# Linear attention scores: factors multiplied in plain float32 instead of as three products of rounded parts

## The diff under test

The float32 factors are no longer rounded and no rest is taken. VectorE writes them straight into the tiles that TensorE reads as keys (`base_f`, `level_k`, `cross_k`) or that the DMA spreads (`base_f`, `level_q`), and one float32 matmul stands where three float32r matmuls stood. ScalarE's `factor_round`, GpSimd's `factor_rests` and `query_rest` and VectorE's `query_rest` are gone; the block layouts are half as large, and so are their clearing and the copies into them. Since there is no second copy of the factors, VectorE waits for the former element's copies and score matmuls before it overwrites them. All tiles but `level_x` now lie in the low memory region.

```diff
-        base_k = Split(dead_early, "base_k", [P, KT, T])
-        level_k = Split(dead_early, "level_k", [P, INNER, N])
-        base_q = dead_early("base_q", [P, 2, KT, T], F32R)
-        level_q = dead_early("level_q", [P, 5, 2, KT, P], F32R)
-        base_x = dead_early("base_x", [P, 2, KT, HT, T], F32R)
-        level_x = dead_early("level_x", [P, 5, 2, KT, HT, P], F32R)
+        level_k = sb("level_k", [P, INNER, N])
+        cross_k = sb("cross_k", [P, N // 2])
+        level_q = sb("level_q", [P, 5, N // 2])
+        base_x = sb("base_x", [P, KT, HT, T])
+        level_x = high.tensor("level_x", [P, 5, KT, HT, P])
...
             def spread_heads(n):
...
-                    sp.wait_ge(query_lo, n * 4 + (1, 2, 4)[piece] + 1)
-                    if piece == 1:
-                        sp.wait_ge(query_lo_pool, n * 2 + 3)
+                    sp.wait_ge(chain, chained(n, ("base3", f"Q{LEVELS[2]}", f"Q{LEVELS[4]}")[piece]))
...
-            factor_rests(0, 0)
-            query_rest(0, 1)
-            query_rest(0, 2)
-            for m in range(1, 6):
-                factor_rests(0, m)
...
-                    for part_k, part_q in ((0, 0), (0, 1), (1, 0)):
-                        first, last = (part_k, part_q) == (0, 0), part_k == 1
-                        if kind == "base":
-                            mm = nc.tensor.matmul(to, part_of(base_k, part_k)[:, c, b * P:b * P + P],
-                                                  base_x[:, part_q, c, :, b * P:b * P + P], start=first, stop=last,
-                                                  skip_group_check=True)
+                    if kind == "base":
+                        mm = nc.tensor.matmul(to, base_f[:, 0, c * T + b * P:c * T + b * P + P], base_x[:, c, :, b * P:b * P + P],
+                                              start=True, stop=True, skip_group_check=True)
...
-                for m in range(6):
-                    factor_round(i + 1, m)
-                    if m == 2:
-                        output_round(i)
-                    if m == 3:
-                        value_round(i + 1)
-                    if m == 4 and i + 2 < B:
-                        round_x(i + 2)
+                output_round(i)
+                value_round(i + 1)
+                if i + 2 < B:
+                    round_x(i + 2)
...
-                ve.wait_ge(fac_lo, n * 6 + 1)
+                ve.wait_ge(spread[0], n * SPREADS + 1)
+                if n > 0:
+                    ve.wait_ge(use_ready, (n - 1) * NU + BASE_DONE + 1)
...
                 for m, h in enumerate(LEVELS):
+                    if m == 2 and n > 0:
+                        ve.wait_ge(use_ready, (n - 1) * NU + KT * PER_C + 1)
+                    if m in (0, 3):
+                        ve.wait_ge(spread[1 + m // 3], n * SPREADS + 1)
...
-                    if m == 0:
-                        query_rest(n, 0)
```

More of the change, by code:

```diff
@@ L140, in linear_attention_pass @@
     NC = len(CHAIN)
-    FACTORS = ["base3"] + [f"Q{h}" for h in LEVELS]
     NU = len(USES)
@@ L152, in sem @@
             return sems.enter_context(nc.semaphore("g_" + name))
-        def dead_early(name, shape, dt=F32):
-            return high.tensor(name, shape, dt)
         low = Region(nc, "g_", shared.start, shared.middle)
-        high = Region(nc, "g_", shared.middle, shared.end)
+        high = Region(nc, "g_", following.late_weights, shared.late)
         names = ["wf", "wq", "wi", "wo"]
@@ L169, in linear_attention_pass @@
         xT = Split(sb, "xT", [P, KT, T])
[L170 to L174, removed]
-        R = a
-        base_f = dead_early("base_f", [P, 2, N])
-        level_f = dead_early("level_f", [P, 5, 2, N // 2])
-        base_k = Split(dead_early, "base_k", [P, KT, T])
-        level_k = Split(dead_early, "level_k", [P, INNER, N])
-        cross_k = Split(dead_early, "cross_k", [P, KT, P])
-        base_q = dead_early("base_q", [P, 2, KT, T], F32R)
-        level_q = dead_early("level_q", [P, 5, 2, KT, P], F32R)
-        base_x = dead_early("base_x", [P, 2, KT, HT, T], F32R)
-        level_x = dead_early("level_x", [P, 5, 2, KT, HT, P], F32R)
+        a = sb("a", [P, N])
+        k = sb("k", [P, N])
+        q = sb("q", [P, N])
+        C = sb("C", [P, N])
+        Dx = sb("Dx", [P, N])
+        R = a
+        base_f = sb("base_f", [P, 2, N])
+        level_k = sb("level_k", [P, INNER, N])
[3 more added lines that the diff above has]
+        level_x = high.tensor("level_x", [P, 5, KT, HT, P])
         V = sb("V", [P, TT, KT, HT, DK])
@@ L213, in linear_attention_pass @@
         d_reset = sem("d_reset"); chain = sem("chain"); tail_chain = sem("tail_chain")
-        fac_hi = sem("fac_hi"); fac_lo = sem("fac_lo"); spread = [sem("spread_base"), sem("spread_low"), sem("spread_high")]
+        spread = [sem("spread_base"), sem("spread_low"), sem("spread_high")]
         use_ready = sem("use_ready"); merged = sem("merged"); cross_read = sem("cross_read"); high_read = sem("high_read")
-        query_lo = sem("query_lo"); query_lo_pool = sem("query_lo_pool"); scales_made = sem("scales_made")
+        scales_made = sem("scales_made")
         o_ps = sem("o_ps"); o_hi = sem("o_hi"); o_lo = sem("o_lo"); sq_made = sem("sq_made")
@@ L222, in linear_attention_pass @@
                    q_made, v_made, k_made, d_reset, chain, tail_chain, cross_read, high_read,
-                   query_lo, query_lo_pool, scales_made, fac_hi, fac_lo,
+                   scales_made,
                    *spread, use_ready, o_ps, o_hi, o_lo, sq_made, msq_made, rms_made, z_made,
@@ L236, in half, with keys_of @@
             return t.rearrange("p (n two h) -> p n two h", two=2, h=h)[:, :, which, :]
[L238 to L247, removed]
+        def keys_of(n):
+            if n == INNER:
+                return cross_k[:].rearrange("p (n h) -> p n h", h=LEVELS[n])
+            return half(level_k[:, n], LEVELS[n], 0)
         def element(t, n):
@@ L296, in spread_heads @@
                         if piece == 0:
-                            src, dst = base_q[rows], base_x[rows, :, :, j, :]
-                            src = src.rearrange("p s k t -> p (s k) t")
-                            dst = dst.rearrange("p s k t -> p (s k) t")
-                        else:
[L301 to L304, removed]
+                            src, dst = base_f[rows, 1].rearrange("p (k t) -> p k t", k=KT), base_x[rows, :, j, :]
+                        else:
+                            src, dst = level_q[rows, lo - 1:hi - 1], level_x[rows, lo - 1:hi - 1, :, j, :]
+                            src = src.rearrange("p n (k t) -> p (n k) t", k=KT)
+                            dst = dst.rearrange("p n k t -> p (n k) t")
+                        sp.dma_start(dst, src).then_inc(spread[piece], 16)
             def residual(n):
@@ L375, in keys @@
                 nc.gpsimd.tensor_scalar(k[:], a[:], -1.0, 1.0, ALU.mult, ALU.add).then_inc(k_made, 1)
-            def factor_rests(n, m):
-                pool.wait_ge(fac_hi, n * 6 + m + 2)
-                if m == 0:
[L381 to L392, removed]
             def power(n, made, out, src, done):
@@ L407, in _ @@
             keys(0)
-            for t in (level_k.hi, level_k.lo):
-                nc.gpsimd.memset(t[:].bitcast(F32), 0.0).then_inc(level_k_zero, 1)
-            nc.gpsimd.memset(base_x[:].bitcast(F32), 0.0).then_inc(base_x_zero, 1)
-            factor_rests(0, 0)
-            query_rest(0, 1)
-            query_rest(0, 2)
-            for m in range(1, 6):
-                factor_rests(0, m)
+            nc.gpsimd.memset(level_k[:], 0.0).then_inc(level_k_zero, 1)
+            nc.gpsimd.memset(base_x[:], 0.0).then_inc(base_x_zero, 1)
             for i in range(B - 1):
@@ L418, in _ @@
                 keys(i + 1)
[L419 to L423, removed]
                 power(i, msq_made, rms, msq, rms_made)
@@ L491, in scores @@
                         pe.wait_ge(spread[0], n * SPREADS + SPREADS + 1)
-                        pe.wait_ge(fac_lo, n * 6 + 2)
+                        pe.wait_ge(chain, chained(n, "base3"))
                     if u == 2:
                         pe.wait_ge(spread[1], n * SPREADS + SPREADS + 1)
-                        pe.wait_ge(fac_lo, n * 6 + 4)
+                        pe.wait_ge(chain, chained(n, f"K{LEVELS[2]}"))
                     if u == 4:
                         pe.wait_ge(spread[2], n * SPREADS + SPREADS + 1)
-                        pe.wait_ge(fac_lo, n * 6 + 6)
@@ L499, in scores @@
-                    if u == 6:
-                        pe.wait_ge(fac_lo, n * 6 + 7)
-                    for part_k, part_q in ((0, 0), (0, 1), (1, 0)):
-                        first, last = (part_k, part_q) == (0, 0), part_k == 1
-                        if kind == "base":
-                            mm = nc.tensor.matmul(to, part_of(base_k, part_k)[:, c, b * P:b * P + P],
-                                                  base_x[:, part_q, c, :, b * P:b * P + P], start=first, stop=last,
```

(47 more changed lines are left out.)

## What the kernel has to compute

```python
q = x @ Wq; q = q * sigmoid(q)
f = x @ Wf; k = 1 - sigmoid(f); g = log_sigmoid(f)
v = x @ Wi                      # all split into 8 heads of 32
def step(S, inp):               # over 256 tokens
    qt, kt, vt, gt = inp
    S = exp(gt)[..., None] * S + kt[..., None] * vt[..., None, :]
    return S, einsum('bhk,bhkv->bhv', qt * scale, S)
o = rms_norm(o) * g_weight
x = layernorm(x + o @ Wo)
```

## The kernel as it stood

| | |
|---|---|
| time, median of 3 runs | 550.09 us (549.89 to 552.89) |
| profiled execution, its own time | 551.61 us |
| span of its slowest core | 549.9 us |
| busy in the span: TensorE | 416.4 us (76%) |
| VectorE | 375.7 us (68%) |
| ScalarE | 250.2 us (46%) |
| GpSimd | 215.4 us (39%) |
| element cycle, 68 to 95 us: VectorE busy | 23.55 of 27.00 us |
| the same: TensorE busy | 22.27 of 27.00 us, mean granted clock 0.88 |
| 122 to 142 us: VectorE, TensorE, GpSimd busy | 17.82, 8.39, 8.80 of 20.00 us |
| 142 to 153 us (last scores): TensorE, VectorE busy | 11.00, 5.36 of 11.00 us, clock 0.81 |

### Its profile

How to read it: one execution, slowest core, us unless ns; L and a number is a source line. 1 busy time by engine, 2 the same in 40 slices (tenths; PEclk the granted TensorE clock), 3 DMA queues, 4 the chain that set the end, 5 groups by cost and what they waited for, 6 DMA issues and landing times.

```text
span 549.9 us, 8955 instructions; the slowest of 8 cores (541.5 to 549.9 us)
## 1 busy us (share of the span) xinstructions
PE 416.4 (76%) x2938; PEld 341.6 (62%) x2938; DVE 375.7 (68%) x873; ACT 250.2 (46%) x629; POOL 215.4 (39%) x315
## 2 busy tenths in 40 slices
PE   3228486694628999999899989997663899999910
PEld 3118385584618877987698769874642677777710
DVE  2995989899515676488938893888988545533335
ACT  7432424344234687348624852586821133333303
POOL 4541341415102455024523451346674555444212
PEclk9757879697766999999999999998876899999975
DMA  6526151522574200110011001199221221211042
GB/s 183 158 47 126 39 98 57 116 59 52 120 220 171 63 1 1 42 36 6 20 60 39 2 5 37 38 282 336 69 77 39 69 69 50 58 58 51 23 148 82
DMA packets 42616, 44.07 MB, mean 80 GB/s; under 512 B 4963, under 2 KB 37989, under 8 KB 42569
## 3 DMA queue, kind: packets, MB, share of 16 engines
q1 hardware_dynamic: 39596, 36.13, 24.3%
q0 software_dynamic: 2976, 7.38, 4.2%
HBM read 25.60 MB, written 11.47 MB: 67 GB/s over the span
## 4 chain that ended last, share of the span: by engine, by line
PE 45%; DVE 20%; ACT 4%; DMA 3%; issue 2%; POOL 1%; SPq 1%; DVEq 0%; ACTq 0%; POOLq 0%
PE c_ring L68 5%; PE c_ring L69 5%; PE c_ring L70 5%; PE c_score L1295 4%; PE c_ring L1330 3%; PE e_yps L68 3%; PE c_ring L1318 3%; PE e_hps L68 2%; PE e_yps L70 2%; PE e_yps L69 2%; DVE c_top L1576 2%; PE e_tps L2214 2%; PE e_hps L70 2%; DVE e_w_lo L2040 2%; PE e_hps L69 2%
## 5 line engine op out<-in xcount | busy, mean ns | idle before, releaser
L1212 POOL TENSOR_SCALAR c_E<-c_E,c_recip 128x256 f32<-128x256 f32 x128 | 58.9, 478 | 66.0 <-DVE c_recip L1582 66.0
L1490 ACT ACTIVATE c_E<-c_score,c_bias 128x256 f32<-128x256 f32 x128 | 59.0, 483 | 0.0
L2139 POOL DMA_INDIRECT expert_shares<-e_y_sb,e_xb x23 | 24.6, 1070 | 47.6 <-DVE e_y_sb L2338 46.3
L1318 PE MATMUL c_ring<-s_ident,c_E 128*128 128x128 f32 x256 | 36.8, 284 | 6.3 <-POOL c_E L1212 4.8
L1576 DVE TENSOR_REDUCE c_top<-c_score 128x4 f32<-128x1024 f32 x32 | 39.0, 1220 | 3.4 <-PE c_score L1295 3.1
L2330 DVE TENSOR_TENSOR e_hT_lo<-e_tps,e_hT_hi 128x512 fp32r<-128x512 f32 x23 | 15.9, 690 | 35.3 <-ACT e_hT_hi L2287 35.3
L1318 PEld LDWEIGHTS c_ring<-s_ident,c_E 128*128 128x128 f32 x256 | 28.6, 144 | 15.9 <-POOL c_E L1212 10.8
L1330 PE MATMUL c_ring<-c_PT,c_V 128*64 128x256 f32 x256 | 34.5, 396 | 0.4 <-DVE c_PT L1559 0.4
L2281 ACT ACTIVATE e_h_f<-e_hps 128x512 f32<-128x512 f32 x23 | 13.7, 597 | 40.2 <-PE e_hps L70 40.2
L515 PE MATMUL g_grp<-g_level_x,g_level_k_hi 128*128 128x256 f32 x128 | 26.3, 305 | 7.0 <-issue 5.9
L546 PE MATMUL g_grp<-g_ones_col,g_sq 128*128 128x1 f32 x32 | 7.4, 351 | 31.8 <-ACT g_sq L653 24.7
(11 more groups left out here) (319 smaller groups left out, 1513.7 us busy)
## 6 DMA issues: line engine op xcount, KB each, us to landing
e_w_raw<-in_L_ffn_w_dram SPq DMA_DIRECT2D x16, 512.0 KB, 10.4
g_level_x<-g_level_q SPq DMA_DIRECT2D x16, 192.0 KB, 3.9
dispatched_rows<-s_unfilled SPq DMA_DIRECT2D x1, 3036.0 KB, 15.8
g_base_x<-g_base_q SPq DMA_DIRECT2D x16, 128.0 KB, 2.6
g_level_x<-g_level_q SPq DMA_DIRECT2D x16, 128.0 KB, 3.5
c_wkv_raw<-in_L_xattn_w_kv_dram SPq DMA_DIRECT2D x4, 512.0 KB, 8.7
e_share<-expert_shares SPq DMA_DIRECT2D x8, 256.0 KB, 5.3
g_x_in<-in_x_dram SPq DMA_DIRECT2D x4, 256.0 KB, 3.3
```

The lines of the kernel that those rows point to most:

```text
L1212: ins = nc.gpsimd.tensor_scalar(e, e, recip[:, p % 4, j, tt:tt + 1], 1.0, ALU.mult, ALU.mult)
L1318: mm = nc.tensor.transpose(to[:, m * P:m * P + P], E[:, p % 4, j, tt, st * P:st * P + P], ident[:])
L1490: ins = nc.scalar.activation(E[:, p % 4, j, tt, :], score[:, 2 * (p % 2) + j, tt, :], ACT.Exp, bias=bias[:, p % 4, j, tt:tt + 1], scale=SCALE,
L2139: nc.gpsimd.indirect_dma_start(shares, bass.IndirectOffsetOnAxis(xb[:, b % XB, D:D + 1].bitcast(I32), 0), y_sb[:, b % YB, :], None, bounds ...
```

## On the chip

Run time went down by 4.3%.

| | before | after |
|---|---|---|
| time, median of 4 runs each | 549.99 us (549.29 to 552.89) | 526.53 us (525.63 to 528.80) |
| ratio to before, with its 95% interval | | 0.957 [0.952, 0.962] |
| profiled execution, its own time | 551.61 us | 527.18 us |
| span of its slowest core | 549.9 us | 525.5 us |
| busy in the span: TensorE | 416.4 us (76%) | 420.2 us (80%) |

The kernel is 23.5 us faster. The last line of the table is the best mark: SyncE issues that load once the last element's scores are done. It moves by 24.4 us, so the gain is made in the linear attention. On core 3, from here on compared with itself, the load is issued at 147.41 and 123.82 us, and from there to the end it takes 401.1 us before and 401.7 after.

A forecast was written before the change was run, and what follows sets the result against it. In the first 150 us VectorE's order was taken to mostly set the pace. Start -4, three cycles at -3 each and last element +3 summed to -10 us, giving 540 us, range 531 to 548.

The forecast's parts named there:

- a net 3 off each of three element cycles: Linear attention's element cycles: 4 us gained in each, less 1 us charged for slower TensorE, three times.
- VectorE sets the pace in the stage: First 150 us: VectorE's order mostly sets the pace, busy about 23.5 of about 27 us per element after the first.
- The figure of 27 us for a cycle: First 150 us: each element after the first takes about 27 us, VectorE busy about 23.5 of it.
- GpSimd's subtractions stretch VectorE's steps, 2.5 us per element: Factor steps: VectorE's take 0.95 us beside GpSimd's subtractions against 0.34; removing these returns about 2.5 us per element.
- The 0.34 us that it set against 0.95: VectorE's steps of the same shape: 0.95 us while GpSimd's subtractions run, against 0.34.
- VectorE's own subtractions cost 1.67 us for the base queries and three times 0.42, about half of the latter hidden: VectorE's path: the change takes off 1.67 us for base queries and three of 0.42 us, about half of these hidden.
- Four microseconds gained in each of three cycles and four at the start, 16 in all: Before TensorE's charges: 4 us gained per element cycle, three times, and about 4 us at the start.
- Part is lost, as VectorE will wait for the output projection and the next transposes: Element cycles: part of the gain is lost as VectorE soon waits for these two instead; no separate size given.
- TensorE costs 1 us in each of three cycles and 3 in the last element: Slower float32 matmuls: 1 us charged per cycle, mostly hidden by VectorE; 3 us in the last element, with nothing to hide it.
- an estimate of 0.43 to 0.5 us for a float32 matmul of 256 columns: Score matmuls: one of full width takes 0.43 to 0.5 us, against 0.36 or 0.63 for three rounded ones.
- these copies would start sooner and be half as large: Copies to the block layout: they start sooner and are half as large; no separate gain given.
- The other side: a clock that stays low, TensorE as the bound, 556 us: Scores: low clock, TensorE bound at some 5 us per element, end near 556 us; slower by over 0.5% given 0.07.

## Afterwards

### Why the prediction was wrong

The prediction was 540 us (531 to 548): faster, but by 10 us where 23.5 were measured. It took 4 us off the start, a net 3 off each of three element cycles, and charged 3 to the last element. Core 3, cut at the first merge of each element's scores into `A`, gives -6.8 us for the start, -15.1 for the three cycles (-9 foretold) and -1.7 for the last element. The direction and the main mechanism were right; the gains were sized too small, and the cost in the last element did not come.

**Main cause.** GpSimd's subtractions held up VectorE's steps, and taking them out gave more than half of the gain. Put back alone, into a tile that nobody reads, they cost 13.7 us (540.2 against 526.5) and stretched VectorE's steps by 13.0 us in all; in the kernel before the same steps were stretched by 10.8, and VectorE's own subtraction for the base queries by some 4 more. Memsets of about the same length in the same places cost no measurable time in the ratio to the kernel before (0.957 both with and without them), and 1.4 us at the end of the stage. The rest of the gain came from VectorE's own subtractions (3.8 us put back alone), ScalarE's rounding (3.6 us), and the waits and doubled copies that the split brought. Against it stands a slower TensorE: with each score block made by one float32 product, and all else as before, the kernel was 0.6 to 1.4% slower.

As a ledger by the time at which the first load for cross attention was issued: 147.1 us before; +5.4 for the float32 product; -8.7 for the waits, the doubled copies and the clearing (a remainder, not measured by a run of its own); -21.2 for the work of the three engines, all put back at once; 122.6 after.

Point by point:

- *VectorE sets the pace in the stage.* Right for the element cycles. It lost 5.1 to 5.4 busy us in each element cycle, and the cycles became 3.4 to 5.9 us shorter. The figure of 27 us for a cycle was wrong: it came from equal windows, not from events. Between first merges, the two regular cycles took 31.9 and 30.9 us.
- *GpSimd's subtractions stretch VectorE's steps, 2.5 us per element.* The mechanism was right, the size somewhat too small. The 0.34 us that it set against 0.95 was only the part of a step that lies on the chain of waits; a whole undisturbed step takes 0.42. The steps' busy time fell from 49.5 to 38.7 us over four elements, and with the subtractions put back alone it was 13 us above the kernel after: 2.7 to 3.3 us per element on VectorE, and 15.4/4 = 3.9 in the time at which the load was issued.
- *VectorE's own subtractions cost 1.67 us for the base queries and three times 0.42, about half of the latter hidden.* Too much for VectorE alone: put back without GpSimd's beside them, they cost 3.8 us over four elements (5.4 by the time of the load). The one for the base queries took 1.75 us before and 0.69 there, so most of its 1.67 was GpSimd's doing as well.
- *Four microseconds gained in each of three cycles and four at the start, 16 in all.* This is the step that failed, as the term that was mis-sized: leaving out the split gave 152.5 - 122.6 = 29.9 us, by the time of the load with one float32 product but all else as before, against the changed kernel. Besides the stretch, it had nothing in the cycles for ScalarE's rounding, which stood ahead of the outputs' rounding in its queue (5.5 us at the end of the stage when put back), and little for the waits of copies and scores for rounding and subtracting.
- *Part is lost, as VectorE will wait for the output projection and the next transposes.* Half right: its idle time ahead of the four steps that take the inputs' rest, just behind the transposes, grew from 8.1 to 11.9 us, of which some 8 are the start in both. Its wait for the projection's norm did not grow (3.0 to 2.6 us).
- *TensorE costs 1 us in each of three cycles and 3 in the last element.* Its sum was right, 6 us against the 5.4 measured with the product alone, though only some 1.4 of them lay behind the last element's first merge; an estimate of 0.43 to 0.5 us for a float32 matmul of 256 columns was right too, at 0.43. But in the changed kernel the last element paid nothing, and this charge of 3 us failed too. From its first merge to the load core 3 took 11.76 us before and 10.03 after: before, the clock was low there, and that came from a wait which the split had made.

That wait can be read in the trace. Before, TensorE's matmuls at the last element's first level block, core 3 (start us, us, line, tiles, idle before):

```profile
131.83 0.39 PE L504 MATMUL g_grp<-g_base_x,g_base_k_lo 128*128 128x512 f32 x1
135.96 0.77 PE L515 MATMUL g_grp<-g_level_x,g_level_k_hi 128*128 128x256 f32 x2 [3.74 <-issue]
```

VectorE's step that frees the bank it needs, in the same run:

```profile
133.22 0.88 DVE L864 SCALAR_TENSOR_TENSOR g_z<-g_grp,g_rms,g_z 128x256 f32<-128x256 f32 x2 [1.27 <-POOL g_rms L396]
```

And the four copies into `level_x` that it needs too, issued from 129.15 to 131.23 us (count: ns to issue, first and last start; then the time to landing):

```profile
L304 SPq DMA_DIRECT2D g_level_x<-g_level_q x4: 586/680/1307, 129.2 to 131.2; - x4
DMA to landing us min/median/max: 3.1/4.1/4.6
```

And windows of core 3 before, in the form used above, the second and third stretch of the last scores:

```profile
136.00:142.20 6.20, 6.20 (x27) 6.04 (x28) 2.53 (x6) 2.73 (x8) 0.63 (x2) 0.52 0.49 123
142.20:147.40 5.20, 5.20 (x38) 4.50 (x41) 2.94 (x6) 1.86 (x6) 0.00 (x0) 1.00 0.01 2
```

TensorE had its base blocks done and idled 3.74 us. The bank was free at 134.10 us, so it was not the bank that ended the wait: the last of the four copies landed at 135.87 (131.23 + 4.64), and the matmul started at 135.96. On all eight cores it started 0.09 us after that landing, and 1.8 to 1.9 us after the bank was free. The copies had waited for VectorE's subtraction (done at 129.13 us) and carried both parts, 192 KB each. Then TensorE worked for 6.2 us at a granted clock of 0.52, near the lower level of 1.2 GHz, until it reached 2.4. After, the same four copies were issued from 107.05 us, carried 96 KB each and took 2.3 us; the last had landed at 111.2, while TensorE was still on its base blocks. It went on without a gap, at 1.00 in these windows:

```profile
113.40:119.50 6.10, 6.10 (x24) 4.25 (x23) 3.72 (x11) 3.28 (x9) 0.88 (x2) 1.00 0.19 58
119.50:123.80 4.30, 4.30 (x22) 3.13 (x25) 2.29 (x6) 1.49 (x6) 0.00 (x0) 1.00 0.17 61
```

VectorE's longer queue alone does not bring the low clock back: with the work of all three engines put back, but copies that wait for none of it and carry one part, all eight cores are at 1.00 from the last element's first merge to the load. With the copies as before and one float32 product, TensorE idled 2.7 to 3.9 us there, and seven cores show 0.77 to 0.87, one 1.00. Whether the wait or the doubled size of the copies weighs more is not shown. The prediction did say that these copies would start sooner and be half as large, but gave it no price of its own.

- *The other side: a clock that stays low, TensorE as the bound, 556 us.* It did not come, and the clock rose instead (0.73 to 1.00 in the last window). With the float32 product alone, and the split kept, the kernel took 558.2 us.

### What to carry to other kernels

Work on GpSimd is not free just because it stands off the critical path. Here each VectorE step with two inputs in SBUF that started beside a GpSimd subtraction stood still until that had ended: a step of 0.42 us took 0.83 beside a subtraction of 0.84, and 1.37 beside one of 1.50. Beside memsets it took 0.42. When a change removes work from several engines, price what each of them held up, in its queue and in its neighbour's, before discounting for new waits. When an engine starts late, look at which of the things it waits for came last: here it was a copy, not the bank. And cut a stage at events of the program, not into equal windows, before reading a cycle off it.

### What the runs showed of the hardware that was not expected

In the start, on two of the eight cores before, one VectorE copy of 128x256 took 7.48 us instead of 0.52. On core 7 the copy was:

```profile
13.72 7.48 DVE L728 COPY g_Dx<-g_C 128x256 f32<-128x256 f32 x1
```

with these on GpSimd beside it:

```profile
13.36 0.74 POOL L375 TENSOR_SCALAR g_k<-g_a 128x512 f32<-128x512 f32 x1 [5.96 <-ACT g_a L599]
...
14.05 1.80 POOL L409 MEMSET g_level_k_hi<- 128x2048 f32 x1
...
15.80 1.80 POOL L409 MEMSET g_level_k_lo<- 128x2048 f32 x1
...
17.54 3.51 POOL L410 MEMSET g_base_x<- 128x4096 f32 x1
```

The copy ends at 21.20 us, with the last of four GpSimd instructions in a row (21.05): it did not get in between them. The two-input steps did not mind memsets, this copy did. What decides it is not shown. On all eight cores the copy began 0.36 us after the same GpSimd instruction. On the other six it took 0.52 to 0.53 us, and there the first memset took 1.94 to 1.96 us instead of 1.80, so the memset seems to have waited instead. None of the eight cores after shows the long copy, but it is not gone with the change: with half as much to clear, one core had a copy of 4.03 us with GpSimd's subtractions put back, one with memsets in their place, and two with all three engines' work put back. The two cores before were the slowest, but only 1.1 us behind the next (549.6 and 549.9 against 548.5), so it explains little of the gain.
